# A graph-attention layer with a feed-forward block on one core: the first stage's low weight halves one strip behind their high halves, and the logits finished ahead of the next statistics

## The chip, the cores and the metric

The kernel runs on one core of a Trainium2 chip. The metric is device time in microseconds (us) for one launch of the whole program. Five engines work side by side and meet only at semaphores: TensorE (PE in the rows, its weight loads PEld), VectorE (DVE), ScalarE (ACT), GpSimd (POOL) and SyncE (SP), which here issues the transfers. Each engine takes its own instructions strictly in the order written; when one waits, all behind it on that engine wait too.

## The reference

For 10,000 nodes with 768 features the reference takes a layer norm, two graph-attention layers over 10,000 edges and self loops (4 heads of 512, then one of 768) and a small feed-forward block, with two residual additions:

```python
x = x + gnn(layernorm(x), edge_index, W1, a1_src, a1_dst, b1, W2, a2_src, a2_dst, b2)
x = x + ffn(layernorm(x)[None], w_fc, b_fc, w_proj, b_proj, alpha_e, alpha_r)[0]

# in gnn, layer 1:  h = elu(gat(x, W1, ..., heads=4));   in gat:
h = (x @ W).reshape(N, heads, d_out)
as_n = einsum('nhd,hd->nh', h, a_src);  ad_n = einsum('nhd,hd->nh', h, a_dst)
e = leaky_relu(as_n[src] + ad_n[dst], 0.2)
```

The first stage needs only the per-node logits `as_n` and `ad_n` of layer 1 (4 heads each). Since they are linear in x, it forms the eight vectors `v1 = W1 . a` once and takes the dot products of the normed rows with them.

## The kernel before, in words

The program is a row of stages with a barrier between them: constants, `stage_logits` (the first stage, the one changed), a softmax over edges, the two layers, a second softmax, an output stage.

`stage_logits` walks over 20 **strips** of 500 nodes (4 tiles of 125 rows), s = 0 to 19. Four strips of x fit on the chip at a time (`NB = 4`). Every engine has a `step(s)`, and the semaphores hold the steps together:

- **SyncE** loads strip s + 4 (L228) into the buffer of strip s after TensorE has turned strip s and VectorE has its statistics (`hold(turned, ...)`, `hold(var_ready, s + 1)`, L224), then stores the finished logits of strip s - 2 (L233).
- **TensorE**, step s: transpose tile 0 (`turn`, L387), the dot products of strip s - 1 (`dots`, L397), transpose tiles 1 and 2, `turn_back(s - 1)` (L409, which brings the eight logits of each node back to rows), transpose tile 3, and up to step 10 three counting matmuls (L596). Before tile 2 it calls `lines_there(s - 1)`, and that is where it waits for VectorE:

```python
                pe.wait_ge(lines_ready, s + 1)
                if within(s, 1):
                    pe.wait_ge(table_ready, s)
```

  In step s this asks that the logits of strip s - 2 be finished, because `turn_back(s - 1)` writes over the PSUM area from which they are read.
- **ScalarE**, step s: copies the four transposed tiles out of PSUM (L353), copies the dot products of strip s - 1 (`copy_lines`, L361), makes sign rows for the counting (L589, up to step 10), and last of all one twelfth of the **high halves** of W1 (`first.high`, L652): W1 is scaled and split into a float16 high part `w1h` and a float16 rest `w1l`, in 12 pieces, for the matmuls of the layer that comes later.
- **VectorE**, step s: `statistics(s + 1)` (eight L291, four L295: mean and variance of the next strip, which raises `var_ready`), `finish(s - 2)` (L302: scales the logits by the inverse deviation; waits for `turned_back` and raises `table_ready`), `first.beside(s)`: from step 8 on one **low half** (L620), which waits for the high half of the same piece; in step 13 also `window_starts` (L626 to L643), a chain of small operations. `first.scaling` (steps 4 and 5) works out the scale of the weights.
- **GpSimd**, step s: seven small operations (L269 to L275) that turn the variance of strip s into the inverse deviation that `finish(s)` reads.

What sets the order is the code as written; nothing is planned or scheduled by a program.

Of the kernel before, what the change touches and what calls it, by code (L numbers as in the profile page):

```python
# [174 lines left out]
def stage_logits(nc, c, io, dr):  # L175
# [3 lines left out]
    with ExitStack() as ctx:  # L179
        m = Mem(nc, ctx, "lgt")  # L180
        shared = m.ps("shared", [128, 512])
        first = FirstWeights(nc, c, io, m, shared[0:4, 128:256], shared[:, 80:84])
# [21 lines left out]
        turned, xt_ready, dots_done, lines_ready, turned_back, table_ready = (m.sem(n) for n in (  # L204
            "turned", "xt_ready", "dots_done", "lines_ready", "turned_back", "table_ready"))
# [4 lines left out]
        def rounds(eng, step, begin=0):  # L210

            for s in range(begin, NS):
                step(s, s % NB, s // NB)

        def within(s, lo=0, hi=NS):

            return lo <= s < hi

        @block.sync
        def _(sp):  # L220
            def hold(sem, value):

                sp.wait_ge(sem, value)
                sp.sem_inc(held, 1)  # L224

            def load(s, b):
                for lo, hi in row_parts(TN):
                    sp.dma_start(x[lo:hi, b], x_rows[s, lo:hi]).then_inc(xin[b], 16)  # L228

            def store(s):  # L230
                hold(table_ready, s + 1)
                for lo, hi in row_parts(TN):
                    sp.dma_start(t_rows[s, lo:hi], table[lo:hi, s].rearrange("p t w -> p (t w)")).then_inc(stored, 16)  # L233

            def step(s, b, j):
                if within(s + NB):
                    hold(turned, NT * s + NT)
                    hold(var_ready, s + 1)
                    load(s + NB, b)
                if within(s - 2):  # L240
                    store(s - 2)

            first.sync(sp)
            load(0, 0)
            for tile, src in ((asrc, "a1_src"), (adst, "a1_dst")):
                sp.dma_start(tile, io[src].rearrange("(a h) d -> a (h d)", a=1).broadcast_to([128, DH])).then_inc(weights, 16)
            for k in range(DC):
                sp.dma_start(w1[:, k], io["W1"][128 * k:128 * k + 128, :]).then_inc(w1_in[k], 16)
            for b in range(1, NB):
                load(b, b)  # L250
            rounds(sp, step)
            store(NS - 2)
            store(NS - 1)
            sp.wait_ge(stored, 32 * NS)
# [24 lines left out]
        @block.vector  # L279
        def _(dve):  # L280
            PER = 2 * NT

            def statistics(u, b, j):

                q = Chain(dve, chain, PER * u)
                dve.wait_ge(xin[b], 32 * (j + 1))
                if within(u, 1):
                    dve.wait_ge(var_ready, u)
                for t in range(NT):
                    for half in range(2):  # L290
                        q.put(nc.vector.bn_stats(stats[:, t, half], x[:, b, t, half * (D // 2):(half + 1) * (D // 2)]))  # L291
                q.wait()
                nc.vector.memset(spare[:], 0.0)
                for t in range(NT):
                    ins = nc.vector.bn_aggr(table[:, u, t, 2 * HEADS:TW1], stats[:, t].rearrange("p a b -> p (a b)"))  # L295
                ins.then_inc(var_ready, 1)

            def finish(s):

                dve.wait_ge(rstd_ready, s + 1)  # L300
                dve.wait_ge(turned_back, s + 1)
                nc.vector.scalar_tensor_tensor(out=table[:, s, :, 0:2 * HEADS], in0=pd, scalar=1.0 / SX,  # L302
                                               in1=table[:, s, :, TW1 - 1:TW1].broadcast_to([TN, NT, 2 * HEADS]),
                                               op0=ALU.mult, op1=ALU.mult).then_inc(table_ready, 1)

            def step(s, b, j):
                if within(s + 1):
                    statistics(s + 1, (b + 1) % NB, j + (b + 1) // NB)
                if s == 0:
                    center()  # L310
                if within(s - 2):
                    dve.wait_ge(turned_back, s - 1)
                    first.scaling(dve, s)
                    finish(s - 2)
                first.beside(dve, s)

            def center():

                dve.wait_ge(vsum_done, 1)
                nc.vector.scalar_tensor_tensor(  # L320
                    out=v1[:, :, 0:2 * HEADS], in0=pv.rearrange("p (a h) -> p a h", a=1).broadcast_to([128, DC, 2 * HEADS]),
                    scalar=-1.0 / D, in1=v1[:, :, 0:2 * HEADS], op0=ALU.mult, op1=ALU.add).then_inc(v_ready, 1)

            first.vector(dve)
            ch = Chain(dve, v_chain)
            ch.put(nc.vector.memset(v1[:], 0.0))
            pc = Chain(dve, picks)
            pc.link(nc.vector.tensor_tensor(pick[:], c.ident[:, 0:2 * HEADS], c.ident[:, DOTS:DOTS + 2 * HEADS], ALU.add))
            for g in range(2, GROUPS):
                pc.link(nc.vector.tensor_tensor(pick[:], pick[:], c.ident[:, DOTS * g:DOTS * g + 2 * HEADS], ALU.add))  # L330
            statistics(0, 0, 0)
            dve.wait_ge(weights, 32)
            for k in range(DC):
                dve.wait_ge(w1_in[k], 16)
                for side, a in ((0, adst), (1, asrc)):
                    for h in range(HEADS):
                        cols = slice(h * HID, h * HID + HID)
                        at = side * HEADS + h
                        dve.wait_ge(v_chain, max(ch.n - 1, 1))
                        ch.put(nc.vector.tensor_tensor_reduce(  # L340
                            out=junk[:, ch.n % 2], in0=w1[:, k, cols], in1=a[:, cols], scale=1.0, scalar=0.0,
                            op0=ALU.mult, op1=ALU.add, accum_out=v1[:, k, at:at + 1]))
            rounds(dve, step)
            finish(NS - 2)
            finish(NS - 1)
# [101 lines left out]
def part_pieces(hi, lo, raw, pieces=PIECES):  # L447

    step = raw.shape[1] // pieces
    for i in range(pieces):  # L450
        at = slice(i * step, i * step + step)
        yield i, hi[:, at], lo[:, at], raw[:, at]
# [62 lines left out]
class FirstWeights:  # L515


    EARLY, RING, LATER = 49, 10, 3
    PARTS, FIRST_PART = 12, 8
    SUMS = 4  # L520

    def __init__(self, nc, c, io, m, pm, pb):
# [83 lines left out]
    def beside(self, dve, s):  # L606
        nc, ch = self.nc, self.ch
        if s == 1:
            dve.wait_ge(self.b_in, 16)
            ch.put(nc.vector.tensor_reduce(self.c.top[:, 3:4], self.c.b1[:], AX.X, ALU.max, apply_absolute_value=True))  # L610
            dve.wait_ge(self.squared, DC)
            ch.link(nc.vector.tensor_reduce(self.c.top[:, 0:1], self.squares[:], AX.X, ALU.add))
            self.scales.begin()
        if s == 13:
            self.window_starts(dve)
        if s >= self.FIRST_PART:
            for i, hi, lo, raw in part_pieces(*self.flat, self.raw, self.PARTS):
                if i == s - self.FIRST_PART:
                    dve.wait_ge(self.hi, i + 1)
                    nc.vector.scalar_tensor_tensor(out=lo, in0=raw, scalar=self.c.scale[:, 0:1], in1=hi, op0=ALU.mult,  # L620
                                                   op1=ALU.subtract).then_inc(self.lo, 1)
# [1173 lines left out]
PARTS = (slice(0, EMBEDS[0]), slice(EMBEDS[0], EMBEDS[1]), slice(EMBEDS[1], EMBEDS[2]))  # L1795
# [462 lines left out]
```

## Time and profile before

| | us |
|---|---|
| median of 3 runs | 3949.11 (3943.14 to 3952.52) |
| the profiled execution, its own time | 3951.36 |
| its span, from the first to the last instruction | 3949.6 |
| first stage, last finish of logits starts | 227.19 |
| mean granted clock of TensorE over the span | 0.952 |

All times in rows are microseconds from the start of the span. A timeline row gives start, duration, engine, line, operation, what is written and what is read, and in brackets the idle time before it with what ended that. "x6" is a run of six alike.

### The profile page before, as it was taken

Reading aid. Unit: us, or ns where it says so; the run is one execution under the profiler, and the core shown is the slowest. Engines: PE = TensorE matmul, PEld = TensorE weight load, DVE = VectorE, ACT = ScalarE, POOL = GpSimd, SP = SyncE. Lnnn points to the kernel's source line nnn. Section 1 sums busy time; section 2 is a strip of 40 time slices with the busy share of each in tenths; the row PEclk is TensorE's granted clock in tenths of the full one; section 3 lists DMA queues with packets and bytes.
Section 4 is the critical chain, followed back from the end, with each engine's and each line's share of the span. In section 5 each row is a group of like instructions: output and inputs, shape, how many; then the busy total and the mean of one; then the engine's idle time right before and its main releaser. Section 6 shows DMA issues by size and latency. Waiting matters only on the chain. (4 is left out here: it accounts for less than half of the span.)

```text
span 3949.6 us, 68088 instructions
## 1 busy us (share of the span) xinstructions
PE 3571.4 (90%) x22134; PEld 2154.7 (55%) x22135; DVE 2411.8 (61%) x5450; ACT 1569.9 (40%) x2596; POOL 756.1 (19%) x1376
## 2 busy tenths in 40 slices
PE   6725499999999999999999999999999996488998
PEld 3511365665565566566556556656655654355665
DVE  7579665465556556555555654654555526699998
ACT  6412344344334434433433443443343325144444
POOL 1256310000000001000000000100000000367665
PEclk8868799999999999999999999999999998699999
DMA  9620111211111111121111111112111100488887
GB/s 245 157 80 4 59 38 40 58 37 44 48 42 46 43 46 50 39 58 37 45 48 41 47 41 42 56 38 59 38 44 48 50 16 11 116 234 241 230 232 215
DMA packets 146225, 302.61 MB, mean 77 GB/s; under 512 B 83695, under 2 KB 83774, under 8 KB 141710
## 3 DMA queue, kind: packets, MB, share of 16 engines
q1 hardware_dynamic: 117531, 205.18, 18.0%
q0 software_dynamic: 27168, 92.72, 8.8%
q8 instruction: 216, 3.54, 0.4%
q14 instruction: 135, 1.11, 0.1%
q10 hardware_dynamic: 1175, 0.07, 0.0%
HBM read 260.43 MB, written 93.94 MB: 90 GB/s over the span
## 5 line engine op out<-in xcount | busy, mean ns | idle before, releaser
L1666 PE MATMUL lay_pm<-w,lay_gh 128*128 128x512 f16 x2560 | 903.3, 378 | 0.0
L1632 PE MATMUL lay_pm<-lay_zh,w1h 128*128 128x500 f16 x1920 | 718.5, 374 | 3.8 <-issue 3.6
L1633 PE MATMUL lay_pm<-lay_zl,w1h 128*128 128x500 f16 x1920 | 718.4, 374 | 0.0
L1634 PE MATMUL lay_pm<-lay_zh,w1l 128*128 128x500 f16 x1920 | 718.4, 374 | 0.0
L1667 PE MATMUL lay_pm<-w,lay_gh 128*128 128x258 f16 x2560 | 699.5, 273 | 0.0
L1280 POOL DMA_INDIRECT lay_raw<-in_x_dram,lay_idx x190 | 195.9, 1031 | 2466.2 <-PE lay_pz L1598 1587.9
L1540 ACT ACTIVATE lay_ex<-lay_pm,b1c,scale 128x500 f32<-128x500 f32 x320 | 245.5, 767 | 809.3 <-PE lay_pm L1634 809.3
L1666 PE MATMUL lay_pm<-w,lay_gl 128*128 128x512 f16 x1280 | 483.9, 378 | 0.0
L1531 ACT ACTIVATE lay_rows_hi<-lay_raw,lay_bias,lay_scale 128x768 f16<-128x768 f32 x190 | 194.8, 1025 | 633.4 <-DMA lay_raw<-in_x_dram,lay_idx 633.4
L1439 DVE TENSOR_SCALAR lay_ex<-lay_ex,scale 128x500 f32<-128x500 f32 x320 | 153.7, 480 | 461.7 <-ACT lay_ex L1540 459.2
L1666 PEld LDWEIGHTS lay_pm<-w,lay_gh 128*128 128x128 f16 x2560 | 250.7, 98 | 281.4
L1523 ACT ACTIVATE lay_zh<-lay_pz 128x400 f16<-128x400 f32 x600 | 296.8, 503 | 216.6 <-PE lay_pz L1598 212.6
L1395 DVE SCALAR_TENSOR_TENSOR lay_zl<-lay_pz,lay_zh 128x400 f16<-128x400 f32 x600 | 308.0, 566 | 118.1 <-ACT lay_zh L1523 117.9
L1354 DVE TENSOR_SCALAR lay_raw<-lay_raw,lay_mean,lay_scale 128x768 f32<-128x768 f32 x190 | 128.7, 678 | 362.8 <-ACT lay_rows_hi L1531 362.3
L1667 PE MATMUL lay_pm<-w,lay_gl 128*128 128x258 f16 x1280 | 349.9, 273 | 0.0
L1596 PE MATMUL lay_pz<-lay_ah,lay_rows_hi 128*128 128x200 f16 x1200 | 300.4, 250 | 16.2 <-POOL lay_gl L1292 7.0
L1632 PEld LDWEIGHTS lay_pm<-lay_zh,w1h 128*128 128x128 f16 x1920 | 195.6, 102 | 214.3 <-issue 9.3
L1634 PEld LDWEIGHTS lay_pm<-lay_zh,w1l 128*128 128x128 f16 x1920 | 187.7, 98 | 217.7 <-issue 0.8
L1597 PE MATMUL lay_pz<-lay_al,lay_rows_hi 128*128 128x200 f16 x1200 | 300.4, 250 | 0.0
L1633 PEld LDWEIGHTS lay_pm<-lay_zl,w1h 128*128 128x128 f16 x1920 | 187.6, 98 | 203.2 <-issue 0.5
L1441 DVE SCALAR_TENSOR_TENSOR lay_y<-lay_ex,scale,lay_y 128x500 f32<-128x500 f32 x320 | 236.6, 739 | 77.7 <-ACT lay_y L1542 77.0
L1598 PE MATMUL lay_pz<-lay_ah,lay_raw 128*128 128x200 f16 x1140 | 283.9, 249 | 0.0
(354 smaller groups left out, 5627.1 us busy)
## 6 DMA issues: line engine op xcount, KB each, us to landing
x<-in_x_dram SPq DMA_DIRECT2D x20, 1500.0 KB, 6.8
out_x<-x SPq DMA_DIRECT2D x100, 288.0 KB
out_own<-h SPq DMA_DIRECT2D x100, 288.0 KB
out_dram<-out_x SPq DMA_DIRECT2D x100, 288.0 KB
lgt_x<-in_x_dram SPq DMA_DIRECT2D x20, 1344.0 KB
h<-lay_h SPq DMA_DIRECT2D x80, 336.0 KB
w<-in_L_gnn_W_dram SPq DMA_DIRECT2D x6, 1024.0 KB, 19.7
sm_wraw<-in_L_gnn_W_dram SPq DMA_DIRECT2D x16, 384.0 KB, 10.3
```

The source lines that it names most:

```text
L1395: nc.vector.scalar_tensor_tensor(out=window_shape(zl, k, i), in0=pz[k][:, 0:2 * HEADS * WN].rearrange("p (k n) -> p k n", n=WN), scalar=1. ...
L1441: nc.vector.scalar_tensor_tensor(out=y[:, k % 2], in0=ex[:, k % 2], scalar=c.scale[:, 10:11], in1=y[:, k % 2], op0=ALU.add, op1=ALU.max).t ...
L1523: nc.scalar.activation(window_shape(zh, k, i), pz[k][:, 0:2 * HEADS * WN].rearrange("p (k n) -> p k n", n=WN), ACT.Copy, scale=1.0 / SA).t ...
L1540: nc.scalar.activation(ex[:, k % 2], p, ACT.Exp, bias=c.b1[:, k:k + 1], scale=c.scale[:, 8:9])\
L1596: pe.matmul(o, high, flat(ah), start=True, stop=False)
L1597: pe.matmul(o, high, flat(al), start=False, stop=False)
L1598: return pe.matmul(o, low, flat(ah), start=False, stop=True)
L1632: pe.matmul(o, c.w1h[:, d, cols], zh[:, d, h], start=(d == 0), stop=False)
L1633: pe.matmul(o, c.w1h[:, d, cols], zl[:, d, h], start=False, stop=False)
L1634: ins = pe.matmul(o, c.w1l[:, d, cols], zh[:, d, h], start=False, stop=(d == DC - 1))
L1666: pe.matmul(oa[:], x[:, k, nodes], wt[:, k, 0:512], **go)
L1667: ins = pe.matmul(ob[:, 0:D + 2 - 512], x[:, k, nodes], wt[:, k, 512:D + 2], **go)
```

## The change

Two edits in VectorE's order of work and one constant. `finish(s - 2)`, with the wait and the scaling ahead of it, now comes before `statistics(s + 1)` in each step. `FIRST_PART` goes from 8 to 7, so that ScalarE makes its twelve high halves in steps 7 to 18, and VectorE takes the low half of a piece in the step after: its steps 8 to 19, as before.

```diff
             def step(s, b, j):
+                if within(s - 2):
+                    dve.wait_ge(turned_back, s - 1)
+                    first.scaling(dve, s)
+                    finish(s - 2)
                 if within(s + 1):
                     statistics(s + 1, (b + 1) % NB, j + (b + 1) // NB)
                 if s == 0:
                     center()
-                if within(s - 2):
-                    dve.wait_ge(turned_back, s - 1)
-                    first.scaling(dve, s)
-                    finish(s - 2)
                 first.beside(dve, s)
...
-    PARTS, FIRST_PART = 12, 8
+    PARTS, FIRST_PART = 12, 7
...
-        if s >= self.FIRST_PART:
+        if s > self.FIRST_PART:
             for i, hi, lo, raw in part_pieces(*self.flat, self.raw, self.PARTS):
-                if i == s - self.FIRST_PART:
+                if i == s - self.FIRST_PART - 1:
                     dve.wait_ge(self.hi, i + 1)
```

VectorE in the strips with low halves; the rows are the difference of its order (a minus stands only in the old order, a plus only in the new, the others in both). L291 to L295 are the statistics of one strip, L302 the finish, L620 a low half.

```order
 L295 BN_AGGR lgt_table<-lgt_stats 125x2 x4
 L302 SCALAR_TENSOR_TENSOR lgt_table<-lgt_shared,lgt_table 125x4x8
-L620 SCALAR_TENSOR_TENSOR w1l<-w,scale,w1h 128x1024
 L291 BN_STATS lgt_stats<-lgt_x 125x6 x8
 L293 MEMSET lgt_spare 1x1
 L295 BN_AGGR lgt_table<-lgt_stats 125x2 x4
+L620 SCALAR_TENSOR_TENSOR w1l<-w,scale,w1h 128x1024
 L302 SCALAR_TENSOR_TENSOR lgt_table<-lgt_shared,lgt_table 125x4x8
```

The old order runs finish, low half, statistics; the new one finish, statistics, low half, and the finish that stands after the statistics now follows the low half too. What the rows do not show is which strip each belongs to: the finish at the head of a step is that of two strips back in both orders, but it now comes ahead of the statistics of the next strip instead of behind them.

VectorE at the start, where the first finish stands (L612 and L466 are part of the scaling of the weights, in step 1):

```order
 L612 TENSOR_REDUCE top<-lgt_squares 128x1
 L466 MEMSET lgt_diag 4x4
-L291 BN_STATS lgt_stats<-lgt_x 125x6 x8
-L293 MEMSET lgt_spare 1x1
-L295 BN_AGGR lgt_table<-lgt_stats 125x2 x4
 L302 SCALAR_TENSOR_TENSOR lgt_table<-lgt_shared,lgt_table 125x4x8
 L291 BN_STATS lgt_stats<-lgt_x 125x6 x8
```

One set of statistics, that of strip 3, has moved from ahead of the finish of strip 0 to behind it; so has every later one by the same step.

ScalarE, where the first high half stands (L353 is a copy of a transposed tile, L361 the copy of the dot products, L589 the signs, L652 a high half):

```order
 L353 ACTIVATE lgt_xt<-lgt_pt 128x6x125
 L589 ACTIVATE lgt_sign<-lgt_thr,lgt_minus_dst 128x200 x3
-L353 ACTIVATE lgt_xt<-lgt_pt 128x6x125 x3
-L361 ACTIVATE lgt_lines<-lgt_pl 128x500
-L353 ACTIVATE lgt_xt<-lgt_pt 128x6x125
-L589 ACTIVATE lgt_sign<-lgt_thr,lgt_minus_dst 128x200 x3
 L353 ACTIVATE lgt_xt<-lgt_pt 128x6x125 x2
 L652 ACTIVATE w1h<-w,scale 128x1024
```

The high half now comes one strip's copies and signs earlier, still behind the copies of tiles 2 and 3 of its step.

## Rows read from the trace of the kernel before

**Rows 1.** The page's head.
```profile
span 3949.6 us, 68088 instructions
```

**Rows 2.** Timeline of VectorE: the last finish of logits.
```profile
227.19 0.19 DVE L302 SCALAR_TENSOR_TENSOR lgt_table<-lgt_shared,lgt_table 125x32 f32<-125x32 f32 x1 [1.31 <-PE lgt_shared L409]
```

**Rows 3.** Stretches: length, busy us (count) of PE, PEld, DVE, ACT, POOL; clock, DMA share, GB/s.
```profile
62.44:93.54 31.10, 30.62 (x240) 19.96 (x239) 21.90 (x82) 23.26 (x41) 10.32 (x32) 1.00 0.90 217
107.28:213.88 106.60, 75.91 (x451) 51.43 (x450) 59.15 (x171) 49.56 (x67) 21.99 (x71) 0.81 0.52 127
```

**Rows 4.** Timeline of all engines, one strip (step 15 of TensorE).
```profile
182.55 0.83 PE L387 MATMUL lgt_pt<-ident,lgt_x 125*128 125x125 f32 x6 [3.08 <-issue]
...
183.22 0.94 PE L409 MATMUL lgt_shared<-lgt_pick,lgt_lines 128*125 128x8 f32 x8
...
184.01 2.53 PE L387 MATMUL lgt_pt<-ident,lgt_x 125*128 125x125 f32 x12
...
185.33 0.80 ACT L353 ACTIVATE lgt_xt<-lgt_pt 128x750 f32<-128x750 f32 x1 [1.11 <-PE lgt_pt L387]
...
186.03 1.14 ACT L652 ACTIVATE w1h<-w,scale 128x1024 f16<-128x1024 f32 x1
...
187.19 1.28 DVE L620 SCALAR_TENSOR_TENSOR w1l<-w,scale,w1h 128x1024 f16<-128x1024 f32 x1 [4.75 <-ACT w1h L652]
188.40 3.77 DVE L291 BATCH_NORM_STATS2 lgt_stats<-lgt_x 125x6 f32<-125x384 f32 x8
...
192.54 0.14 DVE L302 SCALAR_TENSOR_TENSOR lgt_table<-lgt_shared,lgt_table 125x32 f32<-125x32 f32 x1
...
192.78 0.30 PE L387 MATMUL lgt_pt<-ident,lgt_x 125*128 125x125 f32 x1 [3.08 <-issue]
```

**Rows 5.** Waits, 110 to 218 us: us in total, times, longest.
```profile
DVE w1l L620 <- ACT w1h L652: 51.2, 11, 6.3
```

**Rows 6.** Timeline of TensorE: one count, turn_back of steps 6 and 19.
```profile
89.07 0.42 PE L596 MATMUL lgt_bank<-lgt_sign,lgt_one 128*1 128x200 bf16 x3
...
93.54 0.94 PE L409 MATMUL lgt_shared<-lgt_pick,lgt_lines 128*125 128x8 f32 x8
...
220.97 0.94 PE L409 MATMUL lgt_shared<-lgt_pick,lgt_lines 128*125 128x8 f32 x8
```

**Rows 7.** Timeline of ScalarE: a high half at full clock and the next dot-product copy.
```profile
109.65 1.13 ACT L652 ACTIVATE w1h<-w,scale 128x1024 f16<-128x1024 f32 x1
...
111.90 0.59 ACT L361 ACTIVATE lgt_lines<-lgt_pl 128x500 f32<-128x500 f32 x1 [0.43 <-PE lgt_pl L397]
```

**Rows 8.** Timeline of VectorE: first and last of the window starts.
```profile
160.34 0.35 DVE L627 TENSOR_SCALAR lgt_row<-lgt_bank 1x200 f32<-1x200 f32 x1
...
165.33 0.25 DVE L643 CAST table<-lgt_total 1x201 int32<-1x201 f32 x1
```

**Rows 9.** Stretches around the end of the transfer backlog, columns as in rows 3.
```profile
109.00:116.00 7.00, 3.65 (x27) 1.66 (x25) 5.14 (x12) 4.91 (x8) 0.20 (x1) 1.00 1.00 243
116.00:120.90 4.90, 4.50 (x22) 4.16 (x23) 0.30 (x5) 0.94 (x2) 2.20 (x7) 0.50 0.30 64
```

**Rows 10.** Timeline of GpSimd: the longest and the last operation of one inverse deviation.
```profile
182.75 1.01 POOL L270 TENSOR_TENSOR lgt_rough<-lgt_ve,lgt_power 125x4 f32<-125x4 f32 x1
...
184.94 0.20 POOL L275 TENSOR_TENSOR lgt_table<-lgt_rough,lgt_sq 125x4 f32<-125x4 f32 x1
```

**Rows 11.** Timeline of VectorE: statistics of strips 5 and 9, waiting for x.
```profile
73.58 3.78 DVE L291 BATCH_NORM_STATS2 lgt_stats<-lgt_x 125x6 f32<-125x384 f32 x8 [3.63 <-DMA lgt_x<-in_x_dram]
...
102.22 3.78 DVE L291 BATCH_NORM_STATS2 lgt_stats<-lgt_x 125x6 f32<-125x384 f32 x8 [2.64 <-DMA lgt_x<-in_x_dram]
```

**Rows 12.** Timeline of TensorE: a tile's six transposes at either clock, and a pause.
```profile
88.30 0.84 PE L387 MATMUL lgt_pt<-ident,lgt_x 125*128 125x125 f32 x6
...
116.41 1.48 PE L387 MATMUL lgt_pt<-ident,lgt_x 125*128 125x125 f32 x6 [3.76 <-issue]
...
119.22 1.49 PE L387 MATMUL lgt_pt<-ident,lgt_x 125*128 125x125 f32 x6
```

## The prediction

> **What bounds the kernel now.** The span is 3949.6 us [rows 1], and the change touches only its first stage, whose last finish starts at 227.19 us [rows 2]; a barrier follows. So the question is how much earlier that finish comes; the rest moves with it. I read, in this order: the stage in stretches, one strip of its later part as a timeline, the waits there, and then the two resources that could take over, TensorE's own work and the transfers of x.
>
> The stretches [rows 3] show two regimes. From 62.44 to 93.54 TensorE does five strips in 31.10 us, 6.2 us each, busy for 30.62 of them at full clock: it is its own bound. From 107.28 to 213.88 ten strips take 106.60 us, 10.7 us each, with every engine idle for a quarter of the time or more and transfers at half share. The difference between the regimes is that from step 8 on there are high and low halves of W1.
>
> The timeline of one such strip [rows 4] closes into a ring. TensorE transposes tile 2 at 182.55, turns back at 183.22, starts tile 3 at 184.01; ScalarE copies it at 185.33, then makes the high half at 186.03; VectorE, idle for 4.75 us, starts the low half at 187.19, the statistics of the next strip at 188.40 and the finish at 192.54; and only then, at 192.78, TensorE may transpose tile 2 of its next step. The legs are 0.67 + 0.79 + 1.32 + 0.70 + 1.16 + 1.21 + 4.14 + 0.24 = 10.23 us, one strip. The wait list agrees: VectorE waits 51.2 us in 11 pieces for high halves, and for nothing else of that size [rows 5]. The ring also makes TensorE pause, and the mean clock in this stretch is 0.81 against 1.00 before [rows 3].
>
> **What the change removes.** The edge from high half to low half goes: the piece that VectorE takes was made a step earlier, before TensorE's current tile 3. And the edge from statistics to finish goes: the finish that TensorE needs for step s stands at the head of VectorE's step s, needs only the turn_back of TensorE's step s - 1 and an inverse deviation two strips old, and no longer stands behind the statistics of strip s + 1. Either cut opens the ring. No instruction is added or taken away, and no transfer.
>
> **What it moves, and what is then queued behind what.** The new wait at the head of VectorE's step is that for the turn_back; behind it stand the statistics. Their result is wanted by SyncE, which issues the load of strip s + 4 only after the statistics of strip s; but these now run right after the turn_back in TensorE's step s - 2, two strips ahead of the turn of strip s, which the load needs as well. So the turn stays the later release and the load queue is not delayed. ScalarE's first high half comes in step 7, beside the signs; the others stand where they stood.
>
> **What paces a strip then.** Three loops are left.
>
> - *TensorE with ScalarE.* TensorE's own work was 30.62 us for five strips [rows 3], 6.1 us with three counts each; without counts (from step 11 on, 0.42 us a step [rows 6]) 5.7. ScalarE has a high half more, but no signs from step 11; with a high half of 1.13 us at 109.65 the next copy of dot products still waited 0.43 us for TensorE [rows 7], so the high half lies beside the dots. I take 6.1 us, between the ends 5.7 and 6.2.
> - *VectorE.* 1.21 + 4.14 + about 0.15 for the finish = 5.5 us [rows 4], under TensorE's strip by 0.6. In step 13 the window starts add 165.33 + 0.25 - 160.34 = 5.24 us [rows 8]. A VectorE step that begins at the end of a turn_back may run two strips less tile 2 and turn_back before TensorE needs the next finish: 12.2 - 0.67 - 0.79 = 10.7 us, and 5.5 + 5.24 + a finish and its signal, 0.4, is 11.1. So 0.4 us is lost there, once.
> - *The transfers.* A strip is 500 x 768 x 4 bytes = 1.536 MB. At the 243 GB/s of a full queue [rows 9] that is 6.3 us. The backlog was worked off just after 116 us (share 0.30 and 64 GB/s from there to 120.90 [rows 9]), up to strip 12, the last one issued by then; seven more at 6.3 us bring strip 19 at 160 us. VectorE wants it after the turn_back in TensorE's step 17, at 93.54 + 11 x 6.1 + 0.8 = 161.4. So x is in time, with little to spare.
>
> One price stands in no row: a low half now begins as the statistics end, just when GpSimd starts its inverse deviation, whose longest operation is 1.01 us and whose other six are 0.20 [rows 10]; in the rows before, that ran beside an idle VectorE [rows 4, 10]. The bounds are nothing (GpSimd has a whole strip to spare) and one such operation per low half. I take nothing, since VectorE's next instruction is already queued while GpSimd waits for a signal first.
>
> A rule speaks for the other end. The Trainium skill (SBUF — State Buffer, Who interferes with whom) says that a VectorE instruction with two SBUF inputs, as the low half has, and a GpSimd instruction that reads SBUF take turns, and that whichever issued first keeps the shared port to its end. By that rule VectorE's strip is 5.5 us where it issues first, as I assume, and up to 6.5 where GpSimd does, which would give the second rival's time; no run here shows it yet.
>
> **The sum.** Up to the turn_back of step 6, at 93.54 us [rows 6], no half of W1 is made and TensorE is the bound in both orders. From there to the turn_back of step 19 before took 220.97 - 93.54 = 127.43 us [rows 6]; after, 13 strips x 6.1 + 0.4 = 79.7. From that turn_back to the last finish, 227.19 - 220.97 = 6.2 us [rows 2, 6], nothing but the last strip's own chain runs, and it stays. Gain: 127.43 - 79.7 = 47.7 us. The profiled execution took 3951.36 us in all (1.76 around its span), so 3903.7 after; it lies 2.25 above the median of the runs, 3949.11, on which I put the forecast: about 3901.5, rounded to 3902.
>
> **Rivals.**
>
> 1. *The transfers set the pace.* For: landings as VectorE saw them, strips 5 to 9, came 28.64 us apart for four [rows 11], 7.16 us each, slower than 6.3. Then strip 19 lands at 102.22 + 10 x 7.16 = 173.8; statistics, low half and finish let tile 2 of step 19 start 5.7 us later, at 179.5, where the sum has it at 93.54 + 79.7 - 0.67 = 172.6: 7 us lost, 3909. Against: by that pace strip 12 would have landed at 123.7, but the queue was empty by 120.9 [rows 9].
> 2. *VectorE becomes the bound.* If each low half waits out one GpSimd operation of 1.01 us, its strip is 6.5 us, 0.4 over TensorE's, in 12 steps: 5 us, 3907. With a wait on all seven operations, 2.2 us, it is 7.7 us, 1.6 over: 19 us, 3921. For: no row shows the two side by side. Against: the order in which they issue.
> 3. *TensorE stays at its low clock and the kernel gets slower.* Place: the strips from step 8 on. Six transposes take 0.84 us at full clock and 1.49 at the low one [rows 12]; a strip of 5.7 us of work, doubled, is 11.4, which over 11 strips after step 8 is 125 us where the same strips now take 220.97 - 107.28 = 113.7 [rows 3, 6]: 12 us more, 3961. By the ratio of the transposes, 1.77, it is 10.1 us a strip: 111 us, with step 7 and 8 much as now, 3946, no change to speak of. It decides where a strip at the low clock passes 10.3 us. For: the clock was 0.50 in the stretch after a pause of 3.76 us [rows 9, 12]. Against: without such pauses it was 1.00 over five strips [rows 3], and the ring that makes them is gone. The Trainium skill (TensorE: Matmul & The Clock Gate, A second HAM failure mode: psum-queue depth-cycling) says that short pauses between groups that cycle through PSUM banks can make the clock swing too. By that rule the same two buffers of tiles would keep this rival alive; the five strips at 1.00 use them and speak against it.
> 4. *One edge of the ring stays*, and the change doesn't do what it says: for instance a high half that is late by a whole step. ScalarE is busy 49.56 of 106.60 us [rows 3], so nothing speaks for that; a strip would lie between 6.1 and 10.3 us, at 8.2 some 3928.
>
> **How the numbers follow.** TensorE paces the strips: 0.70, own range 3895 (5.7 us a strip, less the scatter of some 4 us that the runs show) to 3907. Transfers: 0.14. VectorE: 0.09. Low clock: 0.04, half of it slower than before and half within 0.2% of it. An edge stays: 0.03. The runs before lie within 0.24% of each other, so about 0.2%, 8 us, is what can be told from no change. Faster by more than that: 0.70 + 0.14 + 0.09 + 0.03 = 0.96, less 0.01 for what I don't see: 0.95; same 0.03, slower 0.02. The range takes in the first rival and most of the second: 3893 to 3917.
>
> **What the profile after would show.** Right: the last finish near 179.5 us; turn_backs about 6.1 us apart from step 7 to step 19; clock near 1.00 there and DMA share near 1 up to about 160 us; no wait of VectorE for high halves, and instead waits for turn_back (L409) of some tenths each; a stall of TensorE of under 1 us at step 14 alone; nothing moved after the first stage but by the shift. Wrong: VectorE waiting on x for more than about 4 us a strip (rival 1), low halves longer than 1.28 us (rival 2), transposes of 1.4 us and more (rival 3). The forecast fails if the later stages, which start 48 us sooner, should not simply move along.

## The result and the profile after

The changed kernel takes 3903.55 us (median of 4 runs, 3901.02 to 3907.62), the kernel before 3946.12 (4 runs) beside it; the ratio is 0.9895, 95% interval 0.9872 to 0.9917. The kernel before was run 24 times more beside the experiments: 7 times beside the first four (median 3947.03), 17 times beside the last three (3945.52). The forecast was 3902.

The first rows are the head of the page after and the last finish of logits, from VectorE's timeline; they answer to [rows 1, 2].

```profile
span 3901.9 us, 68088 instructions
```

```profile
184.60 0.19 DVE L302 SCALAR_TENSOR_TENSOR lgt_table<-lgt_shared,lgt_table 125x32 f32<-125x32 f32 x1 [5.04 <-PE lgt_shared L409]
```

The last finish comes 42.6 us earlier (227.19 - 184.60). The two spans differ by 47.7 us; the other 5.1 are scatter of the later stages: from the memset of `sm_prev` in the softmax stage (L973) to the end, the nine traces of this study take 3708.8 to 3717.0 us, the kernel before the longest of all, with no order by what was changed.

The stretches after, from turn_back to turn_back (columns as in [rows 3], which they answer to):

```profile
61.96:92.97 31.01, 30.55 (x240) 19.96 (x239) 23.84 (x86) 23.20 (x41) 9.26 (x31) 1.00 0.91 219
99.10:135.19 36.09, 35.04 (x278) 23.15 (x277) 27.70 (x79) 31.45 (x49) 17.30 (x40) 1.00 1.02 236
135.19:155.21 20.02, 14.44 (x90) 10.09 (x89) 19.42 (x65) 9.38 (x13) 6.06 (x17) 0.74 0.98 218
155.21:178.33 23.12, 22.11 (x179) 15.03 (x178) 18.89 (x48) 18.67 (x25) 13.58 (x28) 1.00 0.47 105
```

The first is as before. In the second, six strips take 36.09 us, TensorE busy for 35.04 of them at full clock: the ring of [rows 4] is gone. The fourth has four strips at 5.78. The third is the flaw: two strips, steps 14 and 15, take 20.02 us, TensorE is busy for 14.44, and the clock is 0.74. TensorE's and VectorE's timelines show it:

```profile
129.41 0.94 PE L409 MATMUL lgt_shared<-lgt_pick,lgt_lines 128*125 128x8 f32 x8
...
135.19 0.94 PE L409 MATMUL lgt_shared<-lgt_pick,lgt_lines 128*125 128x8 f32 x8
...
139.52 0.86 PE L387 MATMUL lgt_pt<-ident,lgt_x 125*128 125x125 f32 x6
145.71 1.48 PE L387 MATMUL lgt_pt<-ident,lgt_x 125*128 125x125 f32 x6 [5.33 <-issue]
```

```profile
133.32 0.18 DVE L302 SCALAR_TENSOR_TENSOR lgt_table<-lgt_shared,lgt_table 125x32 f32<-125x32 f32 x1
135.00 3.78 DVE L291 BATCH_NORM_STATS2 lgt_stats<-lgt_x 125x6 f32<-125x384 f32 x8 [1.50 <-DMA lgt_x<-in_x_dram]
...
139.16 0.35 DVE L627 TENSOR_SCALAR lgt_row<-lgt_bank 1x200 f32<-1x200 f32 x1
...
144.24 1.26 DVE L620 SCALAR_TENSOR_TENSOR w1l<-w,scale,w1h 128x1024 f16<-128x1024 f32 x1
145.44 0.17 DVE L302 SCALAR_TENSOR_TENSOR lgt_table<-lgt_shared,lgt_table 125x32 f32<-125x32 f32 x1
```

VectorE's step 13 begins at 133.32 though its turn_back was over at 130.35 (129.41 + 0.94), because the step before had also begun late; then its statistics wait for x until 135.00. The window starts follow, and the finish that TensorE waits for comes at 145.44. TensorE has paused 5.33 us (the profile writes "issue" for it; by the code it is tile 2 waiting for this finish) and comes back at the low clock: six transposes take 1.48 us instead of 0.86. The waits of the stage, 60 to 185 us (us in total, times, longest), answer to [rows 5]:

```profile
DVE lgt_stats L291 <- DMA lgt_x<-in_x_dram: 8.9, 9, 1.6
PE lgt_pt L387 <- issue: 5.3, 1, 5.3
DVE w1l L620 <- ACT w1h L652: 1.9, 1, 1.9
```

The 51.2 us of waits for high halves have become 1.9. VectorE waited for x before too, 60 to 230 us:

```profile
DVE lgt_stats L291 <- DMA lgt_x<-in_x_dram: 12.1, 5, 3.6
```

But those five waits were over at strip 9, ahead of the slow strips. Now there are nine, up to the last strips.

### The profile page after: what moved, and what is told of

It reads as the page before. It is cut to its first block and busy times, and to the rows that moved or that the text cites. A ratio compares the mean times of both kernels' runs of the same rounds, so it can differ in the third digit from the quotient of the medians.

```text
span 3901.9 us, 68088 instructions
## 1 busy us (share of the span) xinstructions
PE 3551.7 (91%) x22134; PEld 2139.8 (55%) x22135; DVE 2412.0 (62%) x5450; ACT 1570.6 (40%) x2596; POOL 762.1 (20%) x1376
## 5 line engine op out<-in xcount | busy, mean ns | idle before, releaser
L1634 PEld LDWEIGHTS lay_pm<-lay_zh,w1l 128*128 128x128 f16 x1920 | 187.7, 98 | 218.1 <-issue 1.3
```

Source lines behind the costliest of these rows:

```text
L1634: ins = pe.matmul(o, c.w1l[:, d, cols], zh[:, d, h], start=False, stop=(d == DC - 1))
```

## The experiments

Seven kernels ran. In the last four, added lines shift the numbers by 1 or 5 (the finish is then L303 or L307, turn_back L410 or L414). All totals are medians, ratios are to the kernel before run on the same chip.

### Each cut by itself

The finish ahead of the statistics, without the later low halves, is the changed kernel with this undone:

```diff
-    PARTS, FIRST_PART = 12, 7
+    PARTS, FIRST_PART = 12, 8
-        if s > self.FIRST_PART:
+        if s >= self.FIRST_PART:
-                if i == s - self.FIRST_PART - 1:
+                if i == s - self.FIRST_PART:
```

> Only the finish moves ahead of the next statistics; high and low half of a piece stay in the same step (8 to 19), so the low half again waits for the high half just made. Theory (either cut alone opens the ring): the legs left are tile 2 to turn_back 0.67, to tile 3 0.79, to its copy 0.98, to the high half 0.70, to the low half 1.16, to the finish 1.21, to tile 2 about 0.4, in all 5.9 us, near TensorE's own 5.8 to 6.1; VectorE waits some tenths to 2 us for each high half without cost to TensorE. Last finish of logits at 182 to 192 us where the whole change has 184.6, and a total of 3901 to 3911 us, ratio to before about 0.990. Rival (the edge from high to low half is what holds the strips): strips stay near 10 us, last finish near 227 us, total near 3946 us.

Measured: 3905.01 us, ratio 0.9889 (0.9873 to 0.9906), last finish at 183.1 us. VectorE's timeline, where its step 11 ends and step 12 begins:

```profile
126.58 1.28 DVE L620 SCALAR_TENSOR_TENSOR w1l<-w,scale,w1h 128x1024 f16<-128x1024 f32 x1 [0.41 <-ACT w1h L652]
127.78 0.18 DVE L302 SCALAR_TENSOR_TENSOR lgt_table<-lgt_shared,lgt_table 125x32 f32<-125x32 f32 x1
127.88 3.77 DVE L291 BATCH_NORM_STATS2 lgt_stats<-lgt_x 125x6 f32<-125x384 f32 x8
```

The low half still waits for its high half, 0.41 us here, but the finish comes straight after it, and TensorE's strips are the same 5.78 us (123.04 to 128.82 from turn_back to turn_back). The pause at the window starts is there too:

```profile
144.37 1.31 PE L387 MATMUL lgt_pt<-ident,lgt_x 125*128 125x125 f32 x6 [4.58 <-issue]
```

VectorE waits for x only once from step 7 on, for 0.36 us. It is the wait for the high half that keeps it behind here: its step 13 begins at 133.56, 3.8 us after its turn_back was over.

The other cut by itself is the kernel before with only the three lines of the constant and the low half changed:

```diff
-    PARTS, FIRST_PART = 12, 8
+    PARTS, FIRST_PART = 12, 7
-        if s >= self.FIRST_PART:
+        if s > self.FIRST_PART:
-                if i == s - self.FIRST_PART:
+                if i == s - self.FIRST_PART - 1:
```

> Only the low halves run one step behind their high halves; the finish stays behind the next statistics. Theory (either cut alone opens the ring): VectorE runs ahead on its own 5.5 us a strip and TensorE waits for nothing but x: here the finish that tile 2 of step s needs stands behind the statistics of strip s + 1, so the landing of x counts one strip earlier than in the whole change, and strips take the pace of x, 6.5 to 7 us. Last finish at 184 to 194 us, total 3903 to 3913 us, ratio about 0.991. Rival (the edge from statistics to finish is what holds the strips): strips near 10 us, last finish near 227 us, total near 3946 us.

Measured: 3905.76 us, ratio 0.9892 (0.9876 to 0.9909), last finish at 186.9 us. The six strips from step 7 to step 13 take 39.59 us, 6.6 us each, as expected. VectorE waits more for x (60 to 200 us), as the finish now stands behind statistics that need the next strip:

```profile
DVE lgt_stats L291 <- DMA lgt_x<-in_x_dram: 17.0, 11, 3.8
```

So either edit alone gives the gain; the second one adds nothing that the runs can tell, as long as x comes as late as here. Neither was run alone with faster x. The stage ends at 183.1, 186.9 and 184.6 us with the finish alone, the low halves alone and both.

### The window starts moved to the end

In the changed kernel, the chain goes from step 13 to step 19, the last one:

```diff
-        if s == 13:
+        if s == NS - 1:
```

> The whole change, and the chain of window starts moves from VectorE's step 13 to step 19, where no statistics follow. Theory A (the pause of 5.3 us and the slower step behind it come from that chain alone): steps 13 to 15 of TensorE take 5.8 us each, last finish at 184.6 - 8.4 = 176 us, total 8 us below the whole change. Theory B (the loads of x would have been late anyway, and the pause gave them time): strips go to the pace of x, 6.6 us at 232 GB/s; strip 19 lands near 168 us, last finish near 181 us, total about 4 us below the whole change.

Measured: 3898.64 us, ratio 0.9875 (0.9859 to 0.9891), but the stage ends at 183.3 us, only 1.3 earlier than with the chain in step 13; the rest of the difference in total is no larger than the scatter of the later stages. Theory A, 176 us, falls; theory B named the cause and was too low by 2 us. VectorE's timeline, statistics of strips 9 and 17:

```profile
101.00 3.78 DVE L291 BATCH_NORM_STATS2 lgt_stats<-lgt_x 125x6 f32<-125x384 f32 x8 [1.50 <-DMA lgt_x<-in_x_dram]
...
158.62 3.78 DVE L291 BATCH_NORM_STATS2 lgt_stats<-lgt_x 125x6 f32<-125x384 f32 x8 [1.60 <-DMA lgt_x<-in_x_dram]
```

The two landings are eight strips and 57.62 us apart, 7.20 us a strip, and VectorE waits for every one of them. Without the pause x sets the pace. TensorE now makes short pauses, and twice the clock falls behind them, after 1.40 us and after 1.56 us:

```profile
128.54:142.88 14.34, 12.69 (x90) 8.29 (x89) 10.90 (x30) 9.37 (x13) 6.26 (x15) 0.88 1.03 223
142.88:158.99 16.11, 14.30 (x91) 9.11 (x90) 11.27 (x31) 9.35 (x13) 7.11 (x19) 0.79 1.01 224
```

VectorE still finds x late there, with the transfers at full share, so the clock is not what sets these strips.

### Faster loads of x

In the changed kernel, every strip but the last is loaded over 128 partitions, 12 rows of the next strip read along; the two places that read x take its first 125 partitions (not shown).

```diff
-        x = m.sb("x", [TN, NB, NT, D])
+        x = m.sb("x", [128, NB, NT, D])
...
             def load(s, b):
-                for lo, hi in row_parts(TN):
-                    sp.dma_start(x[lo:hi, b], x_rows[s, lo:hi]).then_inc(xin[b], 16)
+                if s == NS - 1:
+                    for lo, hi in row_parts(TN):
+                        sp.dma_start(x[lo:hi, b], x_rows[s, lo:hi]).then_inc(xin[b], 16)
+                    return
+                rows = io["x"][SN * s:SN * s + 128 * NT].rearrange("(p t) d -> p t d", t=NT)
+                for t in (0, NT // 2):
+                    sp.dma_start(x[:, b, t:t + NT // 2], rows[:, t:t + NT // 2]).then_inc(xin[b], 16)
```

> The whole change, with each strip of x (but the last) loaded as 128 partitions in two transfers of two tiles each, 12 rows of the next strip read along, instead of 112 and 13 partitions. The weights, loaded over 128 partitions, came at 410 to 450 GB/s in the trace of the changed kernel where x came at 232. Theory (late x puts VectorE 4.6 us behind before the window starts, and that is why their 5.2 us cost a pause of 5.3 us and not about 1): if x comes at 350 GB/s or more, VectorE waits for x no more after the start, the pause shrinks to about 1 us, last finish near 177 us, total 7 to 8 us below the whole change. Rival (the window starts cost that pause whatever x does): the pause stays near 5 us and the last finish within 1 us of 184.6. If x still comes at about 232 GB/s, nothing changes and this tells nothing of the two.

Measured: 3892.12 us, ratio 0.9854 (0.9838 to 0.9871), last finish at 174.7 us, both better than I gave: about 2.5 us of it is the start, as the turn_back of step 6 comes at 90.50 instead of 92.97. The rates tell why; GB/s in 40 slices, first this kernel from 20 to 52 us (weights, then x), then the changed kernel from 35 to 58 us (x alone):

```profile
GB/s 430 430 399 451 399 440 430 399 461 369 451 410 410 405 415 438 384 461 392 402 438 384 461 392 415 438 399 445 392 415 438 384 223 23 0 0 0 0 0 0
```

```profile
GB/s 256 299 299 256 299 335 192 150 64 256 256 235 278 321 278 278 214 235 235 86 214 192 299 256 235 235 256 299 192 235 235 107 278 235 214 256 214 150 278 256
```

At the start x comes as fast as the weights; later the transfers are idle a third of the time, and VectorE waits for x no more. The window starts, still in step 13, cost a pause of 0.94 us, after which the transposes run at full speed; the stretch from the turn_back of step 7 to that of step 19 has the clock at 1.00:

```profile
138.84 0.83 PE L392 MATMUL lgt_pt<-ident,lgt_x 125*128 125x125 f32 x6 [0.94 <-issue]
```

```profile
96.64:168.41 71.77, 68.28 (x543) 45.68 (x542) 65.52 (x188) 59.50 (x85) 35.60 (x82) 1.00 0.63 209
```

So the theory holds and its rival falls: all but 0.94 of the pause of 5.33 us was late x, spent at the one step that had no slack left.

The next kernel has both edits, the faster loads and the window starts in step 19:

> The whole change, x over 128 partitions, and the window starts in VectorE's step 19. With x over 128 partitions alone the pause at step 14 was 0.94 us and the last finish came at 174.7 us. Theory (with x in time the window starts cost only that pause, and TensorE with ScalarE paces all strips): every strip from step 11 at 5.78 us, last finish at 173.7 us, total 1 us below x over 128 partitions alone, which the runs can hardly tell. Rival (something else, as the chain of small operations now ahead of the last finishes, holds the end): last finish at 175 us or later.

The finishes of VectorE: how many, the shortest, median and longest in ns, and the start of the first and the last:

```profile
L307 DVE SCALAR_TENSOR_TENSOR lgt_table<-lgt_shared,lgt_table x20: 138/192/193, 60.6 to 173.7; 125x32 f32<-125x32 f32 x20
```

173.7 us to the tenth; the total is 3890.51 us, ratio 0.9856 (0.9841 to 0.9872), not to be told from x over 128 partitions alone. Both are some 55 us under the kernel before; by their last finishes the stage ends 9.9 and 10.9 us earlier than with the change.

Then the cut of the loads: the tile and its readers are as above, but the transfers are cut by partitions again (the last strip keeps its 125 rows). In place of the loop over `row_parts`:

```diff
+                rows = io["x"][SN * s:SN * s + (128 if s < NS - 1 else TN) * NT].rearrange("(p t) d -> p t d", t=NT)
+                for lo, hi in ((0, 112), (112, 128 if s < NS - 1 else TN)):
+                    sp.dma_start(x[lo:hi, b], rows[lo:hi]).then_inc(xin[b], 16)
```

> The whole change, with each strip of x (but the last) loaded over 128 partitions, 12 rows of the next strip read along, but cut into partitions 0 to 111 and 112 to 127 as before, instead of two pairs of tiles. If the cut at 112 is what makes x slow (7 neighbouring partitions for each of 16 engines), x comes at 220 to 250 GB/s again, VectorE waits for x, the pause at step 14 is 5 us and the last finish within 2 us of 184.6. If the odd rest of 13 partitions was the slow part, x comes at 350 GB/s or more and the last finish near 175 us.

One run: 3903.66 us, last finish at 187.7 us, 1 us past the bound I gave, with a pause of 6.5 us. From 100 to 120 us it moves 226 GB/s at full share:

```profile
100.00:120.00 20.00, 19.46 (x155) 12.82 (x154) 14.05 (x39) 18.20 (x31) 8.46 (x21) 1.00 1.04 226
```

So it is not the odd 13 rows behind the cut that make x slow. That it is the cut at partition 112 is not shown, for the lengths of the pieces differ as well: a partition gets 12,288 bytes in one piece in this kernel and the changed one, 6,144 in the faster loads, 8,192 in those of the weights. No run loads pieces of 12,288 bytes over 128 partitions, or short ones with the cut. The trace of the changed kernel leaves this rival alive: stores of `h` (600 to 1200 us) are cut at row 112 too, in pieces of 3,072 bytes, and such a piece takes 121 ns (median), 25 bytes a ns; x's pieces take 769 ns from 35 to 58 us, 16 bytes a ns.

### Faster x without the change

The edit of the faster loads above, made on the kernel before:

> The kernel before, with x loaded over 128 partitions in two transfers of two tiles. Theory (the ring over high half, low half, statistics and finish held the strips, and x did not): strips from step 9 stay at 10.2 us; only the start (3 us, as in the changed kernel with the same loads) and steps 7 and 8, which waited for x (1.4 us), gain: last finish at 222 to 224 us, total 3 to 6 us below the kernel before. Rival (late x was a part of the slow strips): strips at 9 us or less, last finish at 212 us or earlier, total 15 us or more below.

Measured: 3944.20 us (12 runs), ratio 0.9993 (0.9984 to 1.0001); last finish at 224.2 us, 3.0 earlier. The total gained less than I gave, 1.3 us, which the interval can't tell from nothing. The rival falls: ten strips take 108.04 us where they took 106.60, and VectorE waits for high halves as before (61.9 us from 60 to 230 us, where it was 56.5):

```profile
102.89:210.93 108.04, 75.84 (x452) 51.73 (x451) 59.17 (x171) 50.34 (x70) 20.46 (x65) 0.81 0.37 124
```

```profile
DVE w1l L625 <- ACT w1h L657: 61.9, 12, 8.5
```

From the turn_back of step 6 to that of step 19 faster x brings nothing while the ring stands (127.37 us, 127.43 without) and 7.5 us once it is open (77.91, 85.36 without); the 2.5 to 3 us besides are the earlier start.

## Why the prediction was right, and where not

**The ring.** Right, and shown: each of the two cuts alone opens it, and faster x does not.

**The pace of TensorE with ScalarE, 6.1 us.** Close: 6.13 up to step 11, 5.78 from there, without the counts. Over 13 strips that is 2.4 us better than the term.

**The window starts, 0.4 us.** This step failed. Steps 14 and 15 took 20.02 us where two strips take 11.56: 8.5 us lost, a pause of 5.33 and a slow return at the low clock. The working assumed that VectorE's step 13 begins at its turn_back and finds x there; it began 2.97 us later and then waited 1.50 for x, 4.5 in all. With x in time the pause was 0.94; by the same working with strips of 5.78 instead of 6.1 us it is 11.1 - 10.1 = 1.0.

**The transfers, 6.3 us a strip, "x is in time".** Wrong, and the reason for the miss above. Statistics found x landing 6.68 us apart after the change (strips 8 to 14, 94.93 to 135.00) and 7.20 with no pause in between. The first rival had the pace, 7.16, from [rows 11], and the wrong place: it charged 7 us at strip 19, but the lateness gathered in VectorE and was paid in step 14, and the pause then let x catch up (the three statistics after it, from 145.54 on, wait for nothing). What I held against it, the empty queue in [rows 9], showed that strip 12 had landed soon after 116 us, not how evenly they land in a full queue.

**The low half beside GpSimd, taken at nothing.** Right. Ten of the twelve low halves take 1.23 us, 0.05 less than before, and the price went to GpSimd, whose first operation took 0.20 us before and 1.12 beside a low half. GpSimd's and VectorE's timelines after:

```profile
105.85 1.12 POOL L269 TENSOR_TENSOR lgt_ve<-lgt_table,lgt_eps 125x4 f32<-125x4 f32 x1 [3.92 <-DVE lgt_table L295]
```

```profile
105.69 1.23 DVE L620 SCALAR_TENSOR_TENSOR w1l<-w,scale,w1h 128x1024 f16<-128x1024 f32 x1
```

It ends at 106.97, just after the low half does (106.92). The Trainium skill (SBUF — State Buffer, Who interferes with whom) says that whichever of the two issued first keeps the shared port to its end; the trace agrees, and VectorE was first by 0.16 us. So the second rival didn't come.

**The low clock, third rival.** Not in the even strips: the clock was 1.00 over 36.09 us with both tile buffers in PSUM cycling, so what the Trainium skill (TensorE: Matmul & The Clock Gate, A second HAM failure mode: psum-queue depth-cycling) describes is not seen in these strips. In the changed kernel the low clock came once after step 7, behind the pause of 5.33 us. It did not follow the pause of 0.94 with faster x, but with the window starts in step 19 it followed pauses of 1.40 and 1.56.

**The fourth rival** didn't come either: the waits for high halves fell from 51.2 to 1.9 us.

**The sum.** The stage ended at 184.6 us, not 179.5: 5.1 late. That is 8.5 - 0.4 = 8.1 for the window starts (measured less forecast), 2.4 less for the pace, and 0.6 less for a start that was earlier. The total still came within 1.6 us of the forecast, and that is in part luck. By medians the kernel gained 42.6 us (3946.12 - 3903.55), not 47.7; but the median that the forecast was taken from, 3949.11 of three runs, was 3.0 us above that of the four runs beside the changed kernel.

## What to carry to other kernels

Draw the waits of one strip as a ring and add up its legs; if they make the strip's time, one cut can open it, and a second may bring no more time, as here. Then lay out the next bound by the times at which data is found landed, not by the mean rate of a full queue, and follow where an engine that falls a little behind each strip will have to pay: at the step with extra work. Compare the rate of each kind of load: where one moves at half the rate of another, try it cut as the other is.

## What the runs showed of the hardware that I had not expected

- Loads of x over partitions 0 to 111 and the rest moved 220 to 250 GB/s with the transfer engines fully busy; over all 128 partitions, in half as long pieces, 400 to 430 in the first 45 us, as the weights. A cut into 112 and 16 was as slow as 112 and 13. The Trainium skill (DMA: Bandwidth & Descriptors, The descriptor swizzle) says that a transfer over 128 partitions gives each of 16 engines the partitions of one port of the on-chip memory. That the other cut loses by crossing ports is a guess: no run here shows the ports, nor tells the cut from the length of the pieces.
- A GpSimd operation of 0.20 us became one of 1.12 when it started 0.16 us into a VectorE operation of 1.23 us with two inputs in SBUF; it ended 0.05 us after it.
